# Second attention of a four-layer transformer kernel: a group of four score blocks is one head pair with both query tiles, with zero products in its first waits

## The chip, the cores and the metric

One Trainium2 chip; the kernel runs on all 8 of its cores. Cores work in pairs on one of four batch elements: each core holds all 256 tokens of its element in its own order (its own half first) up to the last layer, where it finishes its own 128 tokens. Nothing is exchanged between cores. The metric is the device time of one execution in microseconds, that of the slowest core; the time given for a kernel is the median of its runs.

## The reference, cut to what matters

Eight sublayers in a row, each added to the residual x after a layer norm: an FP8 product attention, a bit-linear FFN, an attention over memory with a mixture of 8 experts, the latent attention below, a mixture of 32 experts, a token-routed one of 4, and a last attention with its mixture of 8. The changed one is the latent attention (second attention):

```python
kv_c = kv @ W_kvc                                       # 256 keys x 64
q_c = q @ W_dq                                          # 256 queries x 96
q_nope = (q_c @ W_uq)  -> 16 heads x 128;   q_rope = _rope(q_c @ W_qr)  -> 16 heads x 64
k_nope = kv_c @ W_uk;  v = kv_c @ W_uv;     k_rope = _rope(kv_c @ W_kr)
scores = (q_nope . k_nope + q_rope . k_rope) * scale    # 16 heads x 256 queries x 256 keys
good = (k_ids <= seg_id) & (k_ids >= seg_id - 8)        # a mask by query, the same for all heads
attn = softmax(where(good, scores, -1e30))
out = (attn . v) @ W_o
x = x + out
```

## The kernel before

Every engine has its own program; they meet in semaphores only, and each engine takes its instructions in order. PSUM has 8 banks of 512 float32 columns. The latent attention works in the absorbed form: `Aq` and `Aqr` (made earlier) turn the latent query qcT (96 x 256) into, for each head, 64 rows against the latent keys and 64 rotary rows, so a head's query block is 128 x 256 and all heads share one 128 x 256 key block KT. `Bo` is W_uv and W_o in one.

**Queries.** A head pair hp has a slot hp % 4 in `qs`, `q_hi` and `q_lo`. TensorE fills a PSUM bank with `fill2`: ("own", j, bank) makes the rows of pair j, ("rope", g, bank) the turned rotary rows of pairs 2g and 2g+1. VectorE reads a fill (`read_fill2`, `read_rope`; semaphore q_fill_read), ScalarE reads two of them (`ACT_FILLS`), the two rotary parts are added (`rotate` on VectorE for pairs 0 and 1, L519 on GpSimd for the others; q2_ready), ScalarE makes the rounded high part (L737, L749; q2_hi_ready), and VectorE (`query_lo`, L1820, pairs 0 and 1) or GpSimd (L524) subtracts it for the low part (q2_split). Scores are made in three products of rounded float32: high by high, high by low, low by high. `FIRST_FILLS` are all made ahead of the loop; `FILLS[i]` are made by TensorE and read by VectorE in step i.

**The loop.** The 16 heads x 2 query tiles of 128 queries are 32 score blocks of 128 x 256, in `QUADS` = 8 groups of four. Group i uses banks 0, 1 or 2, 3 (`head_scores`). Before, i = 2g + tt: four heads (pairs 2g and 2g+1) with query tile tt. TensorE's program in step i is written out by hand: scores(i) (L1186, 12 products, after prob(i-2), semaphore attn2_p_ready), the fills of the step, transposes of quad i-2 (L1204), output products of quad i-3 (L1219, with kvc, into a half of bank 6), and from step `Y_FROM` = 5 the products with Bo (L1230) into bank 7. VectorE in step i: `masked(i)` (L1781, four blocks: mask, scale and maximum), then prob(i-1) (L1850, divides all four blocks by their sums), then the reads of the step's fills, then its half of a move of transposed blocks (L1858, late quads). ScalarE in step i: exp(i) (L764, four blocks), the move of quad i-2 (L744), the move of an output oT (L773), and in steps 0, 2, 4 the high parts of the next two pairs (`query_hi`, L737). GpSimd has additions and low parts only (L519, L524), before them two products with the cosines (L512).

`idle_products` (L895) are products of zeros by the identity that write to a bank not in use, 128 x 512 bf16 each. They stand ahead of the turns of layer norms in the kernel before, none of them in this loop. L1387 is the first instruction of a layer norm, so two of them delimit a stage. L1162 and L1165 are the fills' products, L1794 and L1807 their reads. The third attention (L1257 to L1314) is near the end of the kernel and uses `masked` too.

Of the kernel before, what the change touches and what calls it, by code (L numbers as in the profile page):

```python
# [25 lines left out]
T = S  # L26
# [100 lines left out]

FILLS = {0: (("own", 4, 4), ("own", 5, 5)), 1: (("rope", 2, 7),), 2: (("own", 6, 7),), 3: (("own", 7, 7),), 4: (("rope", 3, 7),)}
FIRST_FILLS = (("own", 0, 4), ("rope", 0, 7), ("own", 1, 5), ("own", 2, 2), ("own", 3, 3), ("rope", 1, 6))
ALL_FILLS = FIRST_FILLS + tuple(f for i in sorted(FILLS) for f in FILLS[i])  # L130
# [34 lines left out]
def build(nc, a, out):  # L165
    ctx = ExitStack()
    with ctx:
# [65 lines left out]
        ET = [big([P, 8, P]) for _ in range(2)]  # L233
        oT = [big([P, 8, P]) for _ in range(NT)]
        Wq3, Wk3 = (big([P, KD, H3 * HP3]) for _ in range(2))
# [216 lines left out]
        def _(pool):  # L452
# [62 lines left out]
            for g in range(1, PAIRS // 2):  # L515
                pool.wait_ge(sem("q_fill_read"), fills_read(next(f for f in ALL_FILLS if f[:2] == ("rope", g))))
                for hp in (2 * g, 2 * g + 1):
                    q1, q2 = (q[KVC:P, :, :] for q in qs[hp % 4])
                    G.tensor_tensor(q1, q1, q2, ALU.add).then_inc(sem("q2_ready"), 1)  # L519

                pool.wait_ge(sem("q2_ready"), 2 * g + 2)
                for hp in (2 * g, 2 * g + 1):
                    pool.wait_ge(sem("q2_hi_ready"), hp + 1)
                    G.tensor_tensor(q_lo[:, hp % 4, :, :], qs[hp % 4][0], q_hi[:, hp % 4, :, :].bitcast(F32), ALU.subtract  # L524
                                    ).then_inc(sem("q2_split"), 1)
                pool.wait_ge(sem("q2_split"), 2 * g + 2)
# [21 lines left out]
        def _(act):  # L548
# [183 lines left out]
            def query_hi(g):  # L732
                for hp in (2 * g, 2 * g + 1):
                    act.wait_ge(sem("q2_ready"), hp + 1)
                    if hp >= 4:
                        act.wait_ge(sem("attn_s_ready"), NT * (hp - 4) // 2 + NT)
                    A.copy(q_hi[:, hp % 4, :, :], qs[hp % 4][0]).then_inc(sem("q2_hi_ready"), 1)  # L737
# [19 lines left out]
            for i in range(QUADS + 3):  # L757
# [12 lines left out]
                if 0 <= p < QUADS:  # L770
                    g, tt = p // 2, p % 2
                    act.wait_ge(sem("attn_o_done"), p + 1)
                    A.copy(oT[tt][:, 2 * g:2 * g + 2, :].rearrange("p j t -> p (j t)"), ps[:, 6, tt * T:(tt + 1) * T]  # L773
                           ).then_inc(sem("attn2_oT_ready"), 1)
# [105 lines left out]
        def _(pe):  # L880
            def turn_xn(name, tiles=NT):


                for t in range(tiles):
                    pe.wait_ge(sem("xn_ready"), XN_TILES[name] + t + 1)
                    for k in range(KD):
                        ins = pe.transpose(ps[:, 6 - k, t * P:(t + 1) * P], xn[:, t, k * P:(k + 1) * P], ident[:, :])
                        if t == tiles - 1:
                            ins.then_inc(sem("xn_turned"), 1)

            def idle_products(name):

                bank, n = IDLE[name]
                for _ in range(n):
                    pe.matmul(ps[:, bank, :], ident16[:, :], zero16[:, :], start=True, stop=True)  # L895

# [276 lines left out]
            for i in range(QUADS + 4):  # L1173
                if i < QUADS:
                    tt, g = i % 2, i // 2
                    if i == 1:

                        pe.wait_ge(sem("q_own_saved"), len(ACT_FILLS))
                    if i >= 2:
                        pe.wait_ge(sem("attn2_p_ready"), i - 1)  # L1180
                    for h in range(4):
                        o = head_scores(i, h)
                        if tt == 0 and h % 2 == 0:
                            pe.wait_ge(sem("q2_split"), 2 * g + h // 2 + 1)
                        for j, (q, k) in enumerate(((q_hi, KT_hi), (q_hi, KT_lo), (q_lo, KT_hi))):
                            ins = pe.matmul(o, q[:, (2 * g + h // 2) % 4, h % 2, tt * P:(tt + 1) * P], k[:, :],  # L1186
                                            start=(j == 0), stop=(j == 2))
                    ins.then_inc(sem("attn_s_ready"), 1)
# [19 lines left out]
                if 0 <= p < QUADS:  # L1208
                    tt = p % 2
                    pe.wait_ge(sem("attn_et_act"), p + 1)  # L1210
                    if p >= SHARE_FROM:
                        pe.wait_ge(sem("attn2_et_dve"), p - SHARE_FROM + 1)
                    if p >= 1:
                        pe.wait_ge(sem("attn2_oT_ready"), p)
                    turned = ET[tt].rearrange("p (h c) t -> p h c t", c=KD)
                    for e in range(2):
                        o = ps[e * KVC:(e + 1) * KVC, 6, tt * T:(tt + 1) * T].rearrange("p (j t) -> p j t", t=P)
                        for c in range(KD):
                            ins = pe.matmul(o, kvc[:, c, :], turned[:, e::2, c, :], start=(c == 0), stop=(c == KD - 1))  # L1219
                    ins.then_inc(sem("attn_o_done"), 1)  # L1220
# [4 lines left out]
                for p in range(i - 3) if i == Y_FROM else range(i - 4, i - 3):  # L1225
                    if i >= Y_FROM and p < QUADS:
                        tt = p % 2
                        pe.wait_ge(sem("attn2_oT_ready"), p + 1)
                        for k in (p // 2 * 2, p // 2 * 2 + 1):
                            ins = pe.matmul(ps[:, 7, tt * D:(tt + 1) * D], oT[tt][:, k, :], Bo[:, k, :], start=False,  # L1230
                                            stop=False, skip_group_check=True)
                        ins.then_inc(sem("attn2_y_ready"), 1)
# [147 lines left out]
        def _(dve):  # L1380
# [396 lines left out]
            def masked(i, left_out, scale):  # L1777

                for h in range(4):
                    score = head_scores(i, h)  # L1780
                    ins = V.tensor_tensor_reduce(out=score, in0=score, in1=left_out, scale=-scale, scalar=-3.0 * NEG, op0=ALU.add,  # L1781
                                                 op1=ALU.min, accum_out=nmx[:, i % 2, h:h + 1])
# [4 lines left out]

            def read_rope(j, bank, hps):
                for hp in hps:
                    if hp >= 4:  # L1790
                        dve.wait_ge(sem("q2_ready"), hp - 3)
                    for h in range(2):
                        rows = slice(h * R2, (h + 1) * R2)
                        ins = V.tensor_tensor(qs[hp % 4][1][KVC:P, h, :], ps[rows, bank, hp % 2 * S:(hp % 2 + 1) * S],  # L1794
                                              qsin[rows, :], ALU.mult)
                        if (hp, h) != (2 * j + 1, 1):
                            ch.do(ins)
# [37 lines left out]
            dve.wait_ge(sem("q_filled"), ALL_FILLS.index(rope1) + 1)  # L1835
            read_rope(1, rope1[2], (2,))
            query_lo(1)
            read_rope(1, rope1[2], (3,)).then_inc(sem("q_fill_read"), 1)
            for i in range(QUADS + 2):
                if i < QUADS:  # L1840
                    dve.wait_ge(sem("attn_s_ready"), i + 1)
                    masked(i, out01[:, i % 2, :], SCALE2)
                p = i - 1
                if 0 <= p < QUADS:
# [3 lines left out]
                    if p >= 4:  # L1848
                        dve.wait_ge(sem("attn_e_turned"), p - 3)
                    V.tensor_tensor(E[p % 4], quad_scores(p), ersum[:, p % 2, :].unsqueeze(2).to_broadcast([P, 4, S]), ALU.mult  # L1850
                                    ).then_inc(sem("attn2_p_ready"), 1)
                for f in FILLS.get(i, ()):
                    read_fill2(f)
# [51 lines left out]
            def row_max3(i):  # L1905
                dve.wait_ge(sem("attn_s_ready"), QUADS + i + 1)
                masked(i, causal01[:, :], SCALE3)

# [168 lines left out]
```

## Time and profile before

| what | value |
|---|---|
| time, median of 3 runs | 321.09 us (319.29 to 344.86) |
| the profiled execution's own time | 322.36 us |
| its span on the slowest core, core 2 | 320.5 us |
| spans of the eight cores | 314.1 to 320.5 us |
| TensorE busy, share of the span | 275.5 us, 86% |
| VectorE busy | 194.0 us, 61% |
| ScalarE busy | 175.8 us, 55% |
| GpSimd busy | 146.5 us, 46% |
| chain of waits, by engine | PE 63%, DVE 17%, ACT 7%, issue 5%, DMA 3%, POOL 3% |
| granted TensorE clock in 40 slices, tenths | 9989799999997799999999999999999995999999 |

PE is TensorE's matmuls, PEld its weight loads, DVE VectorE, ACT ScalarE, POOL GpSimd. A share of busy time is a mean over stages with different limits. The second attention lies in slices 11 to 19 of the 40 (8 us each).

### The profile page before, as it was taken

Reading aid. Unit: us, or ns where it says so; the run is one execution under the profiler, and the core shown is the slowest. Engines: PE = TensorE matmul, PEld = TensorE weight load, DVE = VectorE, ACT = ScalarE, POOL = GpSimd, SP = SyncE. Lnnn points to the kernel's source line nnn. Section 1 sums busy time; section 2 is a strip of 40 time slices with the busy share of each in tenths; the row PEclk is TensorE's granted clock in tenths of the full one; section 3 lists DMA queues with packets and bytes.
Section 4 is the critical chain, followed back from the end, with each engine's and each line's share of the span. In section 5 each row is a group of like instructions: output and inputs, shape, how many; then the busy total and the mean of one; then the engine's idle time right before and its main releaser. Section 6 shows DMA issues by size and latency. Waiting matters only on the chain.

```text
span 320.5 us, 5148 instructions; the slowest of 8 cores (314.1 to 320.5 us)
## 1 busy us (share of the span) xinstructions
PE 275.5 (86%) x1768; PEld 222.2 (69%) x1776; DVE 194.0 (61%) x507; ACT 175.8 (55%) x427; POOL 146.5 (46%) x141
## 2 busy tenths in 40 slices
PE   1178898989987789999888999998988978899996
PEld 0134755879855677866677999986966856588885
DVE  4787577976648668582737765574656973542121
ACT  1597556745214647575684666632754752476651
POOL 2000004578306342605097898851928400089970
PEclk9989799999997789999999999999999995999999
DMA  6999920267920000000136564447047000787400
GB/s 165 236 298 329 297 113 1 59 189 197 287 75 2 0 0 2 3 0 2 49 107 190 149 174 157 132 131 265 2 143 250 3 0 0 187 302 250 150 0 16
DMA packets 13564, 39.36 MB, mean 123 GB/s; under 512 B 2603, under 2 KB 4139, under 8 KB 13323
## 3 DMA queue, kind: packets, MB, share of 16 engines
q1 hardware_dynamic: 13539, 39.04, 40.5%
q8 instruction: 14, 0.23, 0.3%
q14 instruction: 11, 0.09, 0.1%
HBM read 38.90 MB, written 0.13 MB: 122 GB/s over the span
## 4 chain that ended last, share of the span: by engine, by line
PE 63%; DVE 17%; ACT 7%; issue 5%; DMA 3%; POOL 3%; SPq 1%; DVEq 0%
PE ps L1093 13%; PE ps L1107 7%; PE ps L1344 7%; PE ps L1186 5%; PE ps L1360 4%; DMA big<-in_w3T 3%; PE ps L1269 2%; PE ps L1230 2%; DVE ps L1781 2%; PE ps L1292 2%; PE ps L1257 2%; PE ps L895 2%; POOL rounded L463 2%; PE ps L1219 2%; DVE big L1850 2%
## 5 line engine op out<-in xcount | busy, mean ns | idle before, releaser
L463 POOL TENSOR_TENSOR rounded<-raw,rounded 128x512 fp32r<-128x512 f32 (+1 forms) x43 | 51.1, 1191 | 37.6 <-ACT rounded L557 37.6
L1093 PE MATMUL ps<-x_hi,rounded 128*128 128x256 f32 x312 | 52.3, 290 | 2.1 <-POOL rounded L463 1.5
L457 POOL TENSOR_TENSOR rstd<-rtmp,neghalf 128x2 f32<-128x2 f32 (+1 forms) x10 | 6.8, 682 | 87.2 <-DVE rtmp L1399 63.4
L1093 PEld LDWEIGHTS ps<-x_hi,rounded 128*128 128x128 f32 x312 | 42.9, 191 | 3.3 <-POOL rounded L463 1.3
L1107 PE MATMUL ps<-rounded 128*128 128x256 f32 x258 | 37.2, 285 | 1.4 <-ACT rounded L692 0.7
L1107 PEld LDWEIGHTS ps<-rounded 128*128 128x128 f32 x258 | 33.5, 191 | 2.3 <-issue 1.9
L704 ACT ACTIVATE big<-ps 128x256 f32<-128x256 f32 x43 | 16.6, 387 | 31.3 <-PE ps L1093 31.2
L469 POOL TENSOR_TENSOR rounded<-raw,rounded 128x256 fp32r<-128x256 f32 x43 | 31.8, 740 | 3.1 <-ACT rounded L563 3.1
L1093 PE MATMUL ps<-x_lo,rounded 128*128 128x256 f32 x156 | 31.5, 283 | 0.0
L557 ACT CAST rounded<-raw 128x512 fp32r<-128x512 f32 (+1 forms) x43 | 25.3, 593 | 0.0
L1093 PEld LDWEIGHTS ps<-x_lo,rounded 128*128 128x128 f32 x156 | 24.3, 191 | 0.1
L539 POOL TENSOR_TENSOR rounded<-big,rounded 128x1024 fp32r<-128x1024 f32 x10 | 23.5, 2379 | 1.2 <-ACT rounded L800 1.2
L1963 DVE SCALAR_TENSOR_TENSOR small<-ps,cw,small 128x256 f32<-128x256 f32 x16 | 7.7, 484 | 26.2 <-ACT small L868 26.1
L895 PE MATMUL ps<-zero,ident 128*128 128x512 bf16 x84 | 22.4, 416 | 0.7 <-issue 0.3
L1344 PE MATMUL ps<-rounded,x_hi 128*128 128x512 f32 x64 | 22.2, 431 | 0.1
L1186 PE MATMUL ps<-KT_hi,rounded 128*128 128x256 f32 x64 | 16.7, 339 | 6.3 <-DVE big L1850 4.0
L764 ACT ACTIVATE ps<-ps,nmx 128x256 f32<-128x256 f32 x32 | 14.3, 446 | 12.6 <-DVE nmx L1781 12.5
L1750 DVE CAST rounded<-ps 128x512 fp32r<-128x512 f32 (+1 forms) x18 | 12.2, 677 | 13.8 <-PE ps L1107 13.5
L1744 DVE TENSOR_TENSOR ps<-ps,big 128x512 f32<-128x512 f32 (+1 forms) x18 | 12.2, 677 | 12.5 <-PE ps L932 8.7
L1781 DVE CUSTOM_DVE_ANT_0 ps<-ps,out 128x256 f32<-128x256 f32 x32 | 12.8, 454 | 10.8 <-PE ps L1186 10.7
L1186 PEld LDWEIGHTS ps<-KT_hi,rounded 128*128 128x128 f32 x64 | 12.6, 226 | 8.9 <-DVE big L1850 5.9
L563 ACT CAST rounded<-raw 128x256 fp32r<-128x256 f32 x43 | 18.0, 418 | 0.0
(309 smaller groups left out, 619.8 us busy)
## 6 DMA issues: line engine op xcount, KB each, us to landing
raw<-in_moe_w SPq DMA_DIRECT2D x35, 384.0 KB, 3.6
big<-in_moe_w SPq DMA_DIRECT2D x10, 768.0 KB, 7.5
raw<-in_moe_w SPq DMA_DIRECT2D x6, 768.0 KB, 7.9
big<-in_Wo SPq DMA_DIRECT2D x1, 2048.0 KB, 15.5
raw<-in_moe_w SPq DMA_DIRECT2D x8, 256.0 KB, 2.7
big<-in_WuqT SPq DMA_DIRECT2D x1, 768.0 KB, 12.9
big<-in_w1T SPq DMA_DIRECT2D x1, 704.0 KB, 8.2
big<-in_w3T SPq DMA_DIRECT2D x1, 704.0 KB, 10.8
```

The costliest lines, as they stand in the source:

```text
L463: G.tensor_tensor(gate_lo[n % GATE_SLOTS][:, 0:width], raw[:, n % RAW, 0:width], gate_hi[n % GATE_SLOTS][:, 0:width].bitcast(F32), ALU.sub ...
L469: G.tensor_tensor(down_lo[n % DOWN_SLOTS], raw[:, n % RAW, gate_width(n):chunk_width(n)], down_hi[n % DOWN_SLOTS].bitcast(F32), ALU.subtra ...
L539: G.tensor_tensor(gu4_lo[u % SPLIT4], unit_parts(u)[0], gu4_hi[u % SPLIT4].bitcast(F32), ALU.subtract).then_inc(sem("gu4_split"), 1)
L557: A.copy(gate_hi[n % GATE_SLOTS][:, 0:width], raw[:, n % RAW, 0:width]).then_inc(sem("gate_hi_made"), 1)
L563: A.copy(down_hi[n % DOWN_SLOTS], raw[:, n % RAW, gate_width(n):chunk_width(n)]).then_inc(sem("down_hi_made"), 1)
L704: ins = A.activation(kept_sg[:, c % KEPT, :], ps[:, bank, 0:T], ACT.Silu)
L895: pe.matmul(ps[:, bank, :], ident16[:, :], zero16[:, :], start=True, stop=True)
L1093: ins = pe.matmul(ps[:, c % GU_BANKS, j * T:(j + 1) * T], w[j][:, k, :], v[:, k, :], start=(i == 0), stop=(i == len(passes) - 1))
L1107: ins = pe.matmul(ps[:, 7, t * D:(t + 1) * D], h[i % 2][:, at:at + P], w, start=False, stop=False, skip_group_check=True)
L1186: ins = pe.matmul(o, q[:, (2 * g + h // 2) % 4, h % 2, tt * P:(tt + 1) * P], k[:, :], start=(j == 0), stop=(j == 2))
L1344: ins = pe.matmul(ps[:, u % SLOT_BANKS4, :], v[:, k, 0:P], w[u % SPLIT4][:, k, :], start=(i == 0), stop=(i == len(passes) - 1))
L1781: ins = V.tensor_tensor_reduce(out=score, in0=score, in1=left_out, scale=-scale, scalar=-3.0 * NEG, op0=ALU.add, op1=ALU.min, accum_out=nm ...
```

## The change

Quad i is now head pair i with both query tiles: block h of the four is head h % 2 of the pair and tile h // 2. The slots of `oT` become one per quad, and the mask depends on h. TensorE waits for one more split pair per quad, not for two more every second quad. Ahead of scores(1) it makes 4 zero products into bank 7, ahead of scores(2) 8 into bank 6, each behind a wait that the bank has been read. VectorE reads only half of the fill rope 1 ahead of its loop (semaphore rope2_read); the low part of pair 1 and the other half come behind masked(0). The fill own 5 is read in step 1 instead of step 0. GpSimd's additions for pairs 2 and 3 wait for their own halves of the read.

```diff
+FILLS_TO_READ = {**FILLS, 0: FILLS[0][:1], 1: FILLS[0][1:] + FILLS[1]}
...
-        oT = [big([P, 8, P]) for _ in range(NT)]
+        oT = [big([P, NT, P]) for _ in range(QUADS)]
...
             for g in range(1, PAIRS // 2):
-                pool.wait_ge(sem("q_fill_read"), fills_read(next(f for f in ALL_FILLS if f[:2] == ("rope", g))))
                 for hp in (2 * g, 2 * g + 1):
+                    if hp == 2:
+                        pool.wait_ge(sem("rope2_read"), 1)
+                        pool.wait_ge(sem("q2_ready"), 2)
+                    else:
+                        pool.wait_ge(sem("q_fill_read"), fills_read(next(f for f in ALL_FILLS if f[:2] == ("rope", g))))
                     q1, q2 = (q[KVC:P, :, :] for q in qs[hp % 4])
                     G.tensor_tensor(q1, q1, q2, ALU.add).then_inc(sem("q2_ready"), 1)
 
                 pool.wait_ge(sem("q2_ready"), 2 * g + 2)
+                pool.wait_ge(sem("q2_split"), 2 * g)
...
                     if hp >= 4:
-                        act.wait_ge(sem("attn_s_ready"), NT * (hp - 4) // 2 + NT)
+                        act.wait_ge(sem("attn_s_ready"), hp - 3)
...
-                    g, tt = p // 2, p % 2
                     act.wait_ge(sem("attn_o_done"), p + 1)
-                    A.copy(oT[tt][:, 2 * g:2 * g + 2, :].rearrange("p j t -> p (j t)"), ps[:, 6, tt * T:(tt + 1) * T]
+                    A.copy(oT[p].rearrange("p j t -> p (j t)"), ps[:, 6, p % 2 * T:(p % 2 + 1) * T]
...
-            def idle_products(name):
-
-                bank, n = IDLE[name]
+            def zero_products(bank, n):
+
                 for _ in range(n):
                     pe.matmul(ps[:, bank, :], ident16[:, :], zero16[:, :], start=True, stop=True)
+
+            def idle_products(name):
+
+                zero_products(*IDLE[name])
...
                 if i < QUADS:
-                    tt, g = i % 2, i // 2
                     if i == 1:
 
                         pe.wait_ge(sem("q_own_saved"), len(ACT_FILLS))
+                    if i == 2:
+                        pe.wait_ge(sem("q_fill_read"), fills_read(("rope", 1, 6)))
+                        zero_products(6, 8)
                     if i >= 2:
                         pe.wait_ge(sem("attn2_p_ready"), i - 1)
+                    if i == 1:
+                        pe.wait_ge(sem("q_fill_read"), fills_read(("rope", 0, 7)))
+                        zero_products(7, 4)
+                    pe.wait_ge(sem("q2_split"), i + 1)
                     for h in range(4):
-                        o = head_scores(i, h)
-                        if tt == 0 and h % 2 == 0:
-                            pe.wait_ge(sem("q2_split"), 2 * g + h // 2 + 1)
+                        o, tt = head_scores(i, h), h // 2
                         for j, (q, k) in enumerate(((q_hi, KT_hi), (q_hi, KT_lo), (q_lo, KT_hi))):
-                            ins = pe.matmul(o, q[:, (2 * g + h // 2) % 4, h % 2, tt * P:(tt + 1) * P], k[:, :],
+                            ins = pe.matmul(o, q[:, i % 4, h % 2, tt * P:(tt + 1) * P], k[:, :],
                                             start=(j == 0), stop=(j == 2))
...
-                        tt = p % 2
                         pe.wait_ge(sem("attn2_oT_ready"), p + 1)
-                        for k in (p // 2 * 2, p // 2 * 2 + 1):
-                            ins = pe.matmul(ps[:, 7, tt * D:(tt + 1) * D], oT[tt][:, k, :], Bo[:, k, :], start=False,
+                        for tt in range(NT):
+                            ins = pe.matmul(ps[:, 7, tt * D:(tt + 1) * D], oT[p][:, tt, :], Bo[:, p, :], start=False,
                                             stop=False, skip_group_check=True)
...
-            def read_rope(j, bank, hps):
+            def read_rope(j, bank, hps, last=None):
+                last = 2 * j + 1 if last is None else last
...
-                        if (hp, h) != (2 * j + 1, 1):
+                        if (hp, h) != (last, 1):
                             ch.do(ins)
...
-            read_rope(1, rope1[2], (2,))
-            query_lo(1)
-            read_rope(1, rope1[2], (3,)).then_inc(sem("q_fill_read"), 1)
+            read_rope(1, rope1[2], (2,), 2).then_inc(sem("rope2_read"), 1)
             for i in range(QUADS + 2):
                 if i < QUADS:
                     dve.wait_ge(sem("attn_s_ready"), i + 1)
-                    masked(i, out01[:, i % 2, :], SCALE2)
+                    masked(i, lambda h: out01[:, h // 2, :], SCALE2)
...
-                for f in FILLS.get(i, ()):
+                if i == 0:
+                    query_lo(1)
+                    read_rope(1, rope1[2], (3,)).then_inc(sem("q_fill_read"), 1)
+                for f in FILLS_TO_READ.get(i, ()):
                     read_fill2(f)
```

## Rows read from the trace of the kernel before

Windows in rows 2, 3 and 9 read: window, us, busy us with instruction counts of PE, PEld, DVE, ACT, POOL, then granted clock, DMA share, GB/s.
Timelines read: start, us, engine, line, operation, operands, count, and in brackets the idle time before it with its releaser.

**Rows 1.** List of cores: span, mean granted clock of TensorE.
```profile
core 2: 320.5 us, clock 0.963
...
core 6: 317.6 us, clock 0.973
```

**Rows 2.** Busy times, the second attention's stage: cores 2, 6, 4 in turn.
```profile
86.57:152.43 65.86, 57.39 (x327) 43.99 (x328) 42.24 (x118) 34.95 (x100) 23.44 (x19) 0.92 0.06 19
...
84.10:147.42 63.32, 55.09 (x329) 41.46 (x328) 42.22 (x118) 34.97 (x100) 23.41 (x19) 0.97 0.06 20
...
84.31:146.08 61.77, 53.46 (x327) 40.30 (x328) 42.05 (x118) 34.91 (x100) 23.41 (x19) 1.00 0.08 27
```

**Rows 3.** Busy times and clock by stretch of that stage, core 2.
```profile
98.50:100.90 2.40, 0.06 (x2) 0.01 (x1) 2.27 (x5) 1.69 (x2) 1.79 (x2) 0.90 0.02 7
100.90:107.70 6.80, 6.80 (x25) 6.08 (x26) 3.82 (x12) 3.17 (x11) 3.17 (x3) 0.53 0.00 0
...
111.00:114.20 3.20, 3.17 (x14) 3.14 (x15) 1.79 (x5) 0.65 (x4) 1.27 (x2) 0.52 0.00 0
```

**Rows 4.** TensorE's timeline, core 2: first scores, zero products.
```profile
21.69 4.22 PE L895 MATMUL ps<-zero,ident 128*128 128x512 bf16 x11
...
97.61 0.35 PE L1186 MATMUL ps<-KT_hi,rounded 128*128 128x256 f32 x1
...
152.45 2.32 PE L895 MATMUL ps<-zero,ident 128*128 128x512 bf16 x10
```

**Rows 5.** Chain of waits in the stage, core 2: start, us, what.
```profile
100.10 0.75 DVE rounded L1820
...
102.54 3.41 PE ps L1162 x8
...
109.75 1.24 DVE big L1850
...
111.03 2.94 PE ps L1186 x12
...
117.15 1.72 PE ps L1186 x12
...
121.88 1.70 PE ps L1186 x12
```

**Rows 6.** VectorE's timeline, core 2: reads of the fills.
```profile
99.19 0.88 DVE L1794 TENSOR_TENSOR big<-ps,qsin 64x256 f32<-64x256 f32 x2
...
104.34 0.69 DVE L1807 TENSOR_TENSOR big<-ps,qcos 128x512 f32<-128x512 f32 x1
...
111.00 1.79 DVE L1794 TENSOR_TENSOR big<-ps,qsin 64x256 f32<-64x256 f32 x4
```

**Rows 7.** GpSimd's timeline and ScalarE's, core 2: the queries' parts.
```profile
97.09 3.19 POOL L512 TENSOR_TENSOR big<-big,qcos 64x512 f32<-64x512 f32 x2 [8.51 <-ACT big L755]
101.89 2.49 POOL L519 TENSOR_TENSOR big<-big 64x512 f32<-64x512 f32 x2 [1.60 <-DVE big L1794]
107.02 2.51 POOL L524 TENSOR_TENSOR rounded<-big,rounded 128x512 fp32r<-128x512 f32 x2 [2.64 <-ACT rounded L737]
...
104.44 0.45 ACT L764 ACTIVATE ps<-ps,nmx 128x256 f32<-128x256 f32 x1 [3.33 <-DVE nmx L1781]
...
106.25 1.15 ACT L737 CAST rounded<-big 128x512 fp32r<-128x512 f32 x2
```

**Rows 8.** Chain of waits, core 4: scores(2) and scores(3).
```profile
105.79 1.83 PE ps L1186 x12
...
110.80 1.71 PE ps L1186 x12
```

**Rows 9.** Busy times, the third attention's stage: cores 2, 1, 6 in turn.
```profile
237.98:273.85 35.87, 31.41 (x199) 22.89 (x200) 22.92 (x65) 18.14 (x52) 10.67 (x6) 0.90 0.24 80
...
234.03:267.62 33.59, 29.00 (x201) 20.84 (x200) 22.90 (x64) 18.14 (x52) 10.66 (x6) 1.00 0.20 75
...
232.96:269.96 37.00, 32.61 (x201) 23.31 (x200) 22.90 (x65) 18.14 (x52) 10.68 (x6) 0.86 0.18 65
```

More of the change, by code:

```diff
@@ L1208, in _ @@
                 if 0 <= p < QUADS:
-                    tt = p % 2
+                    half = p % 2
                     pe.wait_ge(sem("attn_et_act"), p + 1)
@@ L1214, in _ @@
                         pe.wait_ge(sem("attn2_oT_ready"), p)
-                    turned = ET[tt].rearrange("p (h c) t -> p h c t", c=KD)
+                    turned = ET[half].rearrange("p (h c) t -> p h c t", c=KD)
                     for e in range(2):
-                        o = ps[e * KVC:(e + 1) * KVC, 6, tt * T:(tt + 1) * T].rearrange("p (j t) -> p j t", t=P)
+                        o = ps[e * KVC:(e + 1) * KVC, 6, half * T:(half + 1) * T].rearrange("p (j t) -> p j t", t=P)
                         for c in range(KD):
@@ L1226, in _ @@
                     if i >= Y_FROM and p < QUADS:
-                        tt = p % 2
                         pe.wait_ge(sem("attn2_oT_ready"), p + 1)
-                        for k in (p // 2 * 2, p // 2 * 2 + 1):
-                            ins = pe.matmul(ps[:, 7, tt * D:(tt + 1) * D], oT[tt][:, k, :], Bo[:, k, :], start=False,
+                        for tt in range(NT):
+                            ins = pe.matmul(ps[:, 7, tt * D:(tt + 1) * D], oT[p][:, tt, :], Bo[:, p, :], start=False,
                                             stop=False, skip_group_check=True)
@@ L1780, in masked @@
                     score = head_scores(i, h)
-                    ins = V.tensor_tensor_reduce(out=score, in0=score, in1=left_out, scale=-scale, scalar=-3.0 * NEG, op0=ALU.add,
+                    ins = V.tensor_tensor_reduce(out=score, in0=score, in1=left_out(h), scale=-scale, scalar=-3.0 * NEG, op0=ALU.add,
                                                  op1=ALU.min, accum_out=nmx[:, i % 2, h:h + 1])
@@ L1906, in row_max3 @@
                 dve.wait_ge(sem("attn_s_ready"), QUADS + i + 1)
-                masked(i, causal01[:, :], SCALE3)
+                masked(i, lambda h: causal01[:, :], SCALE3)
             def probs3(p):
```

## The prediction

> **What bounds the kernel now.** I read the list of cores first, then the busy times and the granted clock by stage, then the chain of waits of the stage that the diff touches, and last the timelines of the single engines. The list of cores [rows 1] shows that the time is that of core 2 (320.5 us) and that core 6, with the same program, needs 317.6 us at a higher mean clock. The stage of the second attention, taken from the first statistics of its layer norm to the first ones of the next, lasts 65.86 us on core 2, 63.32 on core 6 and 61.77 on core 4 [rows 2]. The busy times of VectorE in the three are equal (42.24, 42.22, 42.05), and the granted clock is 0.92, 0.97 and 1.00. So 4.09 us of core 2's stage are TensorE's clock and nothing else.
>
> The clock by stretch on core 2 [rows 3] shows where. TensorE has 0.06 us of work between 98.5 and 100.9; from 100.9 to 107.7 it is busy throughout and the mean clock is 0.53, the lower level of 1.2 GHz for nearly all of it. It is again idle before 111.0, and then runs at 0.52 to 114.2. The first gap is 2.3 us long: scores of quad 0 start at 97.61 [rows 4], with head pair 0, and the second half waits for pair 1, whose low part VectorE makes at 100.10 behind two reads. The second gap is some 2 us: scores(2) wait for prob(0), which VectorE does only after masked(1), which waits for the slow scores(1).
>
> The chain [rows 5] then shows the loop that remains once the clock is back: scores(3) start at 117.15, scores(4) at 121.88. One quad costs 4.73 us: 1.72 of scores on TensorE, 1.73 of the masked maxima, 1.24 of the probabilities, and hops. TensorE and VectorE take turns in it. Fills, transposes, exponentials and GpSimd's splits lie beside it. The diff does not shorten this cycle; it changes how the loop is entered.
>
> **The change, part by part.** Times below are core 2's, on the axis of the trace; up to 97.61 nothing differs.
>
> *A group is one head pair.* The counts stay: 12 score products, 8 transposes, 8 output products and 2 products with Bo for each of 8 quads, with the same shapes, and the same VectorE and ScalarE work. The layout costs nothing. What moves is the need: quad 0 needs pair 0 only. All 12 products run from 97.61 at full clock; twelve take 1.72 us with their start and tail [rows 5] and some 1.5 behind other work, so they end at about 99.1. The gap of 2.3 us goes. The fills own 4 and own 5 follow at once; their eight products took 3.41 us at the lower clock [rows 5], so about 1.8 at the higher one: to 101.0.
>
> *VectorE ahead of the loop.* The low part of pair 1 and the second rope read are moved behind masked(0). The read for pair 2 starts at 99.19 and ends at 100.07 [rows 6]. Then masked(0) runs 100.1 to 101.8 instead of 102.7 to 104.3, the low part of pair 1 (0.75 us [rows 5]) to 102.5, the read of pair 3 (0.88, as the row of the pair-2 read) to 103.4, and own 4 (0.69 [rows 6]) to 104.1.
>
> *Zero products.* Ten of them took 2.32 us at full clock with their tail [rows 4], 0.215 us each. Four (0.9 us) run from 101.0 to 101.9, inside the wait for pair 1's low part at 102.5; eight (1.7 us) inside the wait for prob(0), below. They cost nothing as long as the clock is up; the cover is the wait, and what they would cost without it is the rival below. Queued behind the four on TensorE are scores(1), behind the eight scores(2); the waits put before them are for rope reads; the first lies ahead of pair 0's low part, the second ends at 103.4, early enough.
>
> *Scores(1)* run 102.5 to 104.25, the rope-2 fill to 105.1, eight zero products to 106.9. Masked(1) runs 104.3 to 106.0 and prob(0) to 107.25. Scores(2) start at 107.3 instead of 111.03 [rows 5].
>
> *GpSimd and ScalarE for pair 2.* GpSimd's two additions (2.49 us the pair [rows 7], 1.25 each) are split by the new waits: pair 2 from 100.3 to 101.6, pair 3 from 103.4 to 104.7. ScalarE ends exp(0) 1.8 us after its maxima, at 103.6 (before: 104.44 to 106.25 [rows 7]), and copies pair 2 to 104.2, pair 3 to 105.3. GpSimd subtracts pair 2 by 105.9, pair 3 by 107.2 (2.51 the pair [rows 7]). Scores(2) need pair 2 only, 1.4 us early, so the wait for prob(0) is the later one. The old order would have needed 107.2 for both as well, so splitting the waits is cover, not gain.
>
> *VectorE in step 1.* Here the change adds to the path. After prob(0) VectorE now reads own 5 (0.69) and rope 2 (1.79 [rows 6]) before masked(2): 107.2 to 109.7, while scores(2) end at 109.0. Own 5 used to be read in a wait of step 0. So masked(2) is 0.65 us late. It ends at 111.35, prob(1) at 112.6, and scores(3) start at 112.65, against 117.15: 4.5 us earlier. Queued behind the own-6 fill, which waits for that rope read to 109.7, are the transposes of quad 0; they end at 111.6, and ScalarE asks for them after exp(2), at 113.2.
>
> *From there on* all waits stand as before. Pair 4 is split by 116.0 (copy after exp(2) and the move of quad 0, 114.1 to 114.7, then 1.27 on GpSimd) and needed at 117.4. The Bo products in step 5 and the last quads keep their order. The stage becomes 65.86 - 4.5 = 61.4 us.
>
> The check is core 4, which had the same idle stretches but kept its clock: its scores(2) and (3) start at 105.79 and 110.80 [rows 8], 26.5 us after its stage's start for the latter, where core 2's take 30.6 and my schedule for it 26.1. So of the 4.5 us only 0.4 is a better order (the first gap goes, the reads in step 1 take most of it back) and 4.1 is clock. The gain exists on cores whose clock fell; core 4 gains 0.4. On core 6 it is 63.32 - 61.4 = 1.9, since only one of its gaps cost it clock. By these numbers core 2 ends at 316.0, core 6 at 315.7, so no other core takes back much.
>
> The stages behind start 4.5 us earlier and are bound by TensorE and by their own chains; the weights of the next mixture already lie in their buffers, so I cost them at nothing. With one exception, the clock of the third attention: its stretch lasts 35.87 us at 0.90 on core 2 and 33.59 at 1.00 on core 1 [rows 9]. It may fall differently once all is moved: up to 2.3 us gained, and about 1.1 lost (on core 6 the stretch lasts 37.00 us at 0.86 [rows 9]). I take 0 for the likeliest.
>
> GpSimd's two products with the cosines took 3.19 us from 97.1, with VectorE busy beside it, and the two additions of the same shape 2.49 [rows 7]. The Trainium skill, SBUF — State Buffer, on ports, says that a VectorE instruction with two SBUF inputs and a GpSimd one exclude each other on a shared port pair. By that rule the moved low part of pair 1, at 101.8, must miss GpSimd's addition of pair 2, which ends at 101.6; if it doesn't, scores(1) come up to 1.25 us later, and the sum is -3.3 instead of -4.5. The two rows agree with the rule; whether the addition is missed only the trace after can tell.
>
> **Rivals.** (a) *The clock falls all the same* on the slowest core. For it: in the third attention it falls [rows 9] with gaps that are no longer than about 1 us, and I leave gaps of 0.6 and 1.1 us after scores(2), where the transposes lie too. Against it: core 4 went through all the same waits, the long ones too, at 1.00 [rows 2], and core 2 is at full clock in scores(3) and (4) with such gaps between [rows 5]. The price is one slow scores (2.94 against 1.72 [rows 5]) and part of a fill or of a second one: 1.2 to 3. That gives a gain of 1.5 to 3.3, so 319.1 to 320.9 on the profiled execution.
> (b) *Zero products in the way: slower.* If the clock is already low at 101.0, the fills last to 102.8, the four products to 104.5, scores(1) to 107.4, rope 2 to 109.2, the eight products 3.4 us more to 112.6, scores(2) to 115.5, and scores(3) start at 118.5: 1.3 us later than before, 323.7. That zero products don't hold the clock by themselves is seen at the kernel's start, where eleven took 4.22 us [rows 4]. It decides once the eight end after prob(0), at 107.3: 0.4 us of slack at full clock. Against it: up to 98.5 the clock is up (0.90 is the mean of the gap itself [rows 3]), it fell only behind the gap that is removed, and now TensorE works on to 101.0.
> (c) *No change of time*: the core that then ends last got no relief, as a clock that falls longer in the third attention takes the place. Core 6 ends at 315.7 by my sum; its third attention would have to lose 4 us more, beyond anything that the eight cores show. It gives 320 to 322.
> (d) *More than the sum*: the third attention keeps its clock too on the slow cores, -4.5 - 2.3, so 315.6 on the profiled execution and 314.3 by the median.
>
> **How the numbers follow.** The profiled execution took 322.36 us for a span of 320.5, and it is 1.27 above the median of 321.09. With 4.5 off it is 317.9; off the median it is 316.6. I predict between the two, 317.2. Chances: forecast (a gain of 3.3 to 5.5) 0.62, (a) 0.14, (b) 0.05, (c) 0.07, (d) and beyond 0.12. The range: the low end takes in (d) by the median, 314.0; the high end takes in most of (a), 320.3. It leaves out (b), most of (c), and the far end of (d). Faster by over 2% means under 314.7, slower over 327.5; about 2% is what a measurement of this kernel can tell from no change. Only (d) reaches the first: 0.13. Nothing that I can price reaches the second; 0.02 for what I don't see. The rest, 0.85, is within 2%.
>
> **What would show it.** Scores(0) as one run of 12 products at 97.6 with nothing idle before its second half; a granted clock of 1.00 from 98 to 115 on all cores; four and eight zero products that end before pair 1's low part and prob(0); scores(3) some 26 us after the stage's first statistics; masked(2) waiting for VectorE's own reads, not for TensorE; a stage of 61.4 us on every core, equal within some tenths; a cycle of 4.7 us after. It is wrong if a core shows the lower clock within the stage, if the eight zero products end later than prob(0), if the split of pair 2 is what scores(2) wait for, or if the stages behind lengthen by what this one gives up.

## The result, and the profile after

The changed kernel takes 317.68 us (median of 20 runs, 314.43 to 319.52), the kernel before 320.16 us beside it (median of 20). The ratio is 0.9919, with a 95% interval of 0.9894 to 0.9944: 2.6 us less, a gain of 0.8%. (The medians are of all executions; the ratios leave out those in the chip's slow state, in which the cores of a die run some per cent longer whatever the kernel.) A later measurement of both kernels on one chip gave 318.78 against 320.37, ratio 0.9943 (0.9906 to 0.9979). The forecast was 317.2 us, from a gain of 4.5 us on the profiled core. The two profiled executions differ by more than that (span 320.5 before, 315.2 after), but over all runs the gain is little more than half of the 4.5 us.

The list of cores of the changed kernel (span, mean granted clock), which answers to [rows 1]:

```profile
core 1: 315.2 us, clock 0.978
core 2: 310.2 us, clock 0.994
...
core 6: 311.5 us, clock 0.995
```

Core 1 now ends last, 5 us behind core 2. But the second attention's stage is equal on the two, and on all eight cores (61.17 to 61.21 us). Busy times and clock of that stage on cores 1, 2 and 6, answering to [rows 2]:

```profile
86.06:147.24 61.18, 55.95 (x341) 41.24 (x340) 41.98 (x118) 35.04 (x100) 23.43 (x19) 1.00 0.05 18
...
83.46:144.64 61.18, 55.94 (x341) 41.23 (x340) 41.96 (x119) 35.02 (x100) 23.45 (x19) 1.00 0.06 18
...
84.64:145.85 61.21, 55.84 (x338) 41.25 (x340) 41.99 (x119) 35.06 (x100) 23.48 (x19) 1.00 0.06 18
```

The granted clock is 1.00 on each, where it was 0.92, 0.97 and 1.00. This is the step on which the whole sum rested, 61.4 us forecast and 61.2 measured. TensorE's timeline on core 2 shows how the loop is entered; its stage starts at 83.46, so 3.11 us are to be added for comparison with [rows 4]:

```profile
94.48 0.35 PE L1198 MATMUL ps<-KT_hi,rounded 128*128 128x256 f32 x1
...
95.98 1.89 PE L1170 MATMUL ps<-qcT,absorbed 96*128 96x256 f32 x8
97.71 1.03 PE L899 MATMUL ps<-zero,ident 128*128 128x512 bf16 x4
99.27 0.39 PE L1198 MATMUL ps<-KT_hi,rounded 128*128 128x256 f32 x1 [0.53 <-DVE rounded L1833]
...
101.67 1.89 PE L899 MATMUL ps<-zero,ident 128*128 128x512 bf16 x8
103.98 0.39 PE L1198 MATMUL ps<-KT_hi,rounded 128*128 128x256 f32 x1 [0.42 <-DVE big L1861]
...
109.42 0.39 PE L1198 MATMUL ps<-KT_hi,rounded 128*128 128x256 f32 x1 [1.02 <-DVE big L1861]
```

The twelve products of scores(0) run as one stretch from 94.48 into the fills. The four zero products fit into the wait and leave 0.53 us of it; the eight leave 0.42, with 0.6 and 0.4 forecast. Scores(3) start at 109.42, 25.96 us after the stage's start; 26.1 was forecast, and it was 30.6. VectorE's timeline on the same core, then GpSimd's, which answer to [rows 6, 7]:

```profile
98.53 0.69 DVE L1833 TENSOR_TENSOR rounded<-big,rounded 128x512 fp32r<-128x512 f32 x1
...
103.84 0.68 DVE L1820 TENSOR_TENSOR big<-ps,qcos 128x512 f32<-128x512 f32 x1
104.55 1.78 DVE L1807 TENSOR_TENSOR big<-ps,qsin 64x256 f32<-64x256 f32 x4
106.37 0.43 DVE L1793 CUSTOM_DVE_ANT_0 ps<-ps,out 128x256 f32<-128x256 f32 x1
...
97.24 1.26 POOL L524 TENSOR_TENSOR big<-big 64x512 f32<-64x512 f32 x1
100.20 1.28 POOL L524 TENSOR_TENSOR big<-big 64x512 f32<-64x512 f32 x1 [1.70 <-DVE big L1807]
101.56 2.49 POOL L530 TENSOR_TENSOR rounded<-big,rounded 128x512 fp32r<-128x512 f32 x2
```

Own 5 and rope 2 are read from 103.84 to 106.33, and masked(2) follows at 106.37, while scores(2) ended at 105.7: VectorE's own reads make masked(2) 0.65 us late, as the prediction has it. The chain of waits, answering to [rows 5], has the loop that was left alone:

```profile
99.27 1.71 PE ps L1198 x12
...
108.14 1.24 DVE big L1861
...
109.42 1.72 PE ps L1198 x12
...
114.14 1.72 PE ps L1198 x12
```

It is 109.42 to 114.14, 4.72 us a quad (4.73 before).

So the stage did what was forecast. The 5 us between core 1 and core 2 come from other stages. Busy times and clock, in pairs: the first mixture's stage (from its layer norm's first statistics) on cores 1 and 2, the second mixture's on cores 0 and 1, the third attention's on cores 1 and 2:

```profile
48.40:86.06 37.66, 34.79 (x257) 30.77 (x256) 27.19 (x63) 19.34 (x53) 24.03 (x25) 0.95 0.50 144
...
47.37:83.46 36.09, 33.23 (x257) 29.59 (x256) 27.18 (x64) 19.33 (x53) 24.03 (x25) 1.00 0.52 150
...
145.29:213.07 67.78, 64.25 (x485) 60.34 (x486) 40.78 (x90) 39.05 (x104) 46.53 (x49) 0.95 0.49 143
...
147.24:213.06 65.82, 61.69 (x487) 57.49 (x486) 40.78 (x89) 38.92 (x104) 46.47 (x49) 1.00 0.50 143
...
232.75:268.62 35.87, 31.48 (x201) 22.89 (x200) 22.91 (x65) 18.14 (x52) 10.68 (x6) 0.90 0.24 74
...
230.16:263.73 33.57, 28.99 (x201) 20.83 (x200) 22.89 (x64) 18.12 (x52) 10.67 (x6) 1.00 0.20 72
```

Each pair is the same work. Where the clock is 0.95 or 0.90 the stage is 1.6, 2.0 and 2.3 us longer. The first and the third of these make 3.9 of the 5.0 us between cores 1 and 2; another 1.0 lies ahead of the first mixture, whose stage starts at 48.40 and 47.37. The diff touches none of it, apart from the shared function for the masked maxima.

### The profile page after: what moved, and what is told of

Same layout as the page of the kernel before. It is cut to its first block, busy times and chain, and to the rows that moved or that the text cites. A ratio compares the mean times of both kernels' runs of the same rounds, so it can differ in the third digit from the quotient of the medians.

```text
span 315.2 us, 5184 instructions; the slowest of 8 cores (310.2 to 315.2 us)
## 1 busy us (share of the span) xinstructions
PE 275.3 (87%) x1788; PEld 220.1 (70%) x1788; DVE 193.6 (61%) x507; ACT 175.6 (56%) x427; POOL 146.4 (46%) x141
## 4 chain that ended last, share of the span: by engine, by line
PE 62%; DVE 16%; ACT 8%; issue 5%; POOL 3%; DMA 3%; SPq 1%; DVEq 0%
PE ps L1101 14%; PE ps L1115 8%; PE ps L1355 7%; PE ps L1371 4%; DMA big<-in_w3T 3%; PE ps L1198 3%; PE ps L1280 2%; DVE ps L1793 2%; PE ps L1241 2%; PE ps L910 2%; PE ps L1303 2%; PE ps L1268 2%; POOL rounded L464 2%; PE ps L1231 2%; ACT big L617 2%
## 5 line engine op out<-in xcount | busy, mean ns | idle before, releaser
L458 POOL TENSOR_TENSOR rstd<-rtmp,neghalf 128x2 f32<-128x2 f32 (+1 forms) x10 | 6.8, 680 | 85.1 <-DVE rtmp L1410 61.3
L899 PE MATMUL ps<-zero,ident 128*128 128x512 bf16 x104 | 26.9, 406 | 0.0
L899 PEld LDWEIGHTS ps<-zero,ident 128*128 128x128 bf16 x104 | 10.4, 105 | 12.1 <-issue 2.6
L545 POOL TENSOR_TENSOR rounded<-raw,rounded 128x1024 fp32r<-128x1024 f32 x6 | 14.5, 2422 | 6.2 <-ACT rounded L805 6.1
```

Of the source, the lines that this page charges most:

```text
L545: G.tensor_tensor(gu4_lo[u % SPLIT4], unit_parts(u)[0], gu4_hi[u % SPLIT4].bitcast(F32), ALU.subtract).then_inc(sem("gu4_split"), 1)
```

## Experiments

Each kernel's stage of the second attention is given over its eight cores, since that is what tells the theories apart; a single time of an execution does not.

**The kernel before, again.** No edit.

> The kernel before once more, for a second profile. Theory C (the cores draw their slow stretches by chance, stage by stage): the second attention's stage again differs from core to core between 61.8 and 66 us with a mean near 64, but other cores are the long ones, and the slowest core of the chip need not be one of them. Rival (the profiled execution was typical): the slowest core again has 65.9 us in this stage, 4.1 us of them by the clock.

Spans, then the second attention's stage on cores 4 and 5 and the first mixture's and the third attention's on core 5:

```profile
core 4: 319.6 us, clock 0.963
core 5: 317.7 us, clock 0.973
```

```profile
85.76:151.64 65.88, 57.51 (x329) 44.03 (x328) 42.24 (x118) 34.91 (x100) 23.43 (x19) 0.92 0.08 24
...
85.65:147.46 61.81, 53.56 (x329) 40.31 (x328) 42.06 (x119) 34.96 (x100) 23.43 (x19) 1.00 0.10 32
...
48.04:85.65 37.61, 34.75 (x257) 31.04 (x256) 27.19 (x63) 19.35 (x53) 24.04 (x25) 0.95 0.47 121
...
233.02:270.11 37.09, 32.70 (x201) 23.39 (x200) 22.90 (x65) 18.14 (x52) 10.67 (x6) 0.86 0.18 67
```

The stage took 61.76 to 65.88 us, mean 62.66 (64.02 in the first profile); one core drew the long form that three had had. It was again the core that ended last, as the rival has it. But with 61.2 us in the stage it would have ended at 314.9, and core 5, which had drawn low clocks in two other stages, at 317.1. The chip's gain would have been 319.6 - 317.1 = 2.5 us. The same replacement in the first profile, core by core, gives 320.5 to 315.8, 4.7 us. So the chip's gain need not be what the profiled core loses: that much of theory C holds, from two profiles.

**No zero products.**

```diff
-                        zero_products(6, 8)
-                        zero_products(7, 4)
```

> The changed kernel without its 12 zero products, all else kept. Theory A (the zero products are what holds TensorE's clock in the waits): the gaps ahead of scores(1) and scores(2) are then about 1.5 and 2.2 us, the granted clock falls to the lower level behind them on some cores, and the second attention's stage, 61.2 us on all eight cores with them, is 61.2 where it does not fall and 62 to 64 where it does; the time lies 1 to 2 us above that of the changed kernel. Theory B (the removal of the first gap by the new order is enough, the zero products are idle weight): the stage is 61.2 us on all cores and the time that of the changed kernel.

318.75 us, ratio to the kernel before 0.9962 (0.9931 to 0.9993). The stage was 61.24 to 61.30 on three cores, 61.94 to 61.98 on three and 62.65 on two, mean 61.87. Core 0's stage, core 1's, TensorE's two waits on core 1 and the fill after scores(2), and last scores(2) on core 3, from its chain of waits:

```profile
84.24:145.48 61.24, 53.20 (x327) 40.02 (x328) 42.00 (x118) 35.06 (x100) 23.48 (x19) 1.00 0.07 26
...
85.34:147.99 62.65, 55.88 (x329) 42.51 (x328) 41.99 (x118) 35.15 (x100) 23.46 (x19) 0.95 0.05 17
...
101.26 0.36 PE L1196 MATMUL ps<-KT_hi,rounded 128*128 128x256 f32 x1 [1.49 <-DVE rounded L1831]
105.99 0.36 PE L1196 MATMUL ps<-KT_hi,rounded 128*128 128x256 f32 x1 [2.20 <-POOL rounded L530]
...
108.35 2.08 PE L1170 MATMUL ps<-qcT,absorbed 96*128 96x256 f32 x4 [0.52 <-DVE big L1805]
...
107.66 2.91 PE ps L1196 x12
```

Both theories were too simple. The clock still falls, on five of eight cores, but only behind the second wait, the one of 2.20 us. Behind the first, 1.49 us, scores(1) took 1.7 us on all eight. On three cores scores(2) are slow (2.91 us instead of 1.7), which costs 0.7 us. On the two others, core 1 among them, scores(2) still run at nearly full speed, and the fill (2.08 us instead of 1.13), the transposes and scores(3) behind them are slow, which costs 1.4 us. Neither is near 4.1. The zero products are worth 0.7 us in the mean over the cores.

**The kernel before with zero products alone.** Before scores(2) as in the changed kernel, and in the middle of scores(0):

```diff
                         o = head_scores(i, h)
+                        if i == 0 and h == 2:
+                            pe.wait_ge(sem("q_fill_read"), fills_read(("rope", 0, 7)))
+                            zero_products(7, 9)
```

> The kernel before with zero products alone: 9 in the wait for pair 1's low part in the middle of scores(0), 8 ahead of scores(2); grouping, reads and waits as before. Theory A: the clock stays up in the stage on all cores and it takes 61.8 us, as on core 4 of the kernel before, so of the stage's 4.7 us at most 0.6 is order; the time is within 0.6 us of the changed kernel's. Rival (the order of the work is what matters): the stage stays between 62 and 66 us on some cores, and the time lies near that of before.

```profile
86.59:148.39 61.80, 57.24 (x346) 41.91 (x345) 42.03 (x119) 34.94 (x100) 23.46 (x19) 1.00 0.07 28
```

61.79 to 61.84 us on all eight cores at a clock of 1.00 (core 3 is shown). This kernel has the old grouping, reads and waits, so the clock accounts for the stage down to 61.8 and the order for 0.6 us. Its time is 319.24 us, ratio 0.9961 (0.9934 to 0.9988). By the medians and ratios that is over 1 us from the changed kernel's, not the 0.6 expected, though the intervals of the two ratios just overlap. In the first mixture, the second and the third attention the clock was low on three, two and four of its profiled cores.

**The new grouping alone.** VectorE's and the fills' order as before, no zero products:

```diff
+            query_lo(1)
+            read_rope(1, rope1[2], (3,)).then_inc(sem("q_fill_read"), 1)
             for i in range(QUADS + 2):
...
-                if i == 0:
-                    query_lo(1)
-                    read_rope(1, rope1[2], (3,)).then_inc(sem("q_fill_read"), 1)
-FILLS_TO_READ = {**FILLS, 0: FILLS[0][:1], 1: FILLS[0][1:] + FILLS[1]}
+FILLS_TO_READ = FILLS
```

> The new grouping alone: quads are head pairs, but VectorE makes the low part of pair 1 and reads all of rope 1 ahead of its loop, own 5 is read in step 0, and there are no zero products. At full clock scores(2) would start some 0.5 us later than in the changed kernel and the stage take 61.2 to 61.7 us. Theory A: TensorE's gap ahead of scores(2) is then about 4 us, the clock falls behind it on most cores, and the stage takes 62.5 to 64 us there. Theory B: 61.2 to 61.7 us on all cores.

```profile
106.77 0.55 PE L1196 MATMUL ps<-KT_hi,rounded 128*128 128x256 f32 x1 [4.04 <-DVE big L1861]
```

TensorE waited 4.04 us ahead of scores(2) (core 3), the clock fell on all eight cores behind it (scores(2) took 2.9 us on each), and yet the stage took only 62.26 to 62.34 us, less than theory A has. 318.57 us, ratio 0.9944 (0.9916 to 0.9973). The cost of a low clock is what work falls under it: here scores(2), a fill and on some cores the transposes, while before, on core 2, it was half of scores(0), two fills, most of scores(1) and then scores(2). The parts do not add up. From 63.3 us (mean of the 16 cores profiled of before) the grouping alone comes to 62.3, the grouping with the new order of the reads to 61.9, zero products alone to 61.8, all together to 61.2. Zero products are the largest single part.

**Own 5 read in step 0.**

```diff
-FILLS_TO_READ = {**FILLS, 0: FILLS[0][:1], 1: FILLS[0][1:] + FILLS[1]}
+FILLS_TO_READ = FILLS
```

> The changed kernel with own 5 read in step 0 again. The prediction's step says that its move to step 1 costs 0.65 us (masked(2) waits for VectorE's reads). If that is a true cost of the move, the stage shortens by about 0.6 us to 60.6. Rival: in step 0 the read would delay masked(1) and with it prob(0) by 0.5 us, and rope 2's read would still end at the same point, so the stage stays at 61.2 within 0.1.

```profile
83.19:144.15 60.96, 55.92 (x341) 41.21 (x340) 41.88 (x119) 35.05 (x100) 23.45 (x19) 1.00 0.07 23
...
105.90 0.43 DVE L1793 CUSTOM_DVE_ANT_0 ps<-ps,out 128x256 f32<-128x256 f32 x1
```

60.96 to 61.02 us on all cores: 0.2 us less, nearer to the rival. The second line is the start of masked(2) on core 3, 22.71 us into the stage, where it was 22.91 with the move (106.37 less 83.46). Masked(1) starts 0.4 us later in exchange. So the 0.65 us were there to be seen, but undoing the move gives most of them back.

**Twice the zero products.** 8 and 16 for 4 and 8.

> The changed kernel with 8 and 16 zero products for 4 and 8. At 0.215 us each and with a cover of 0.6 us ahead of scores(1) and 0.4 us ahead of scores(2), scores(2) start 1.5 us later and the stage takes 62.0 us on all cores, 0.8 more than with the 12 (the delay of scores(2) is partly hidden by VectorE's reads). Rival: if the waits hide all of them, it stays at 61.2; if nothing hides them, 61.2 + 12 x 0.215 = 63.8.

Its zero products on core 3, the stage on core 1, then a late stretch of core 1 and the same of core 2:

```profile
97.59 1.89 PE L899 MATMUL ps<-zero,ident 128*128 128x512 bf16 x8
...
101.62 3.62 PE L899 MATMUL ps<-zero,ident 128*128 128x512 bf16 x16
...
86.02:147.79 61.77, 57.75 (x353) 42.49 (x352) 42.00 (x118) 35.07 (x100) 23.44 (x19) 1.00 0.06 21
276.00:314.00 38.00, 38.00 (x161) 31.53 (x160) 8.65 (x15) 19.79 (x40) 26.76 (x12) 0.81 0.38 122
...
276.00:314.00 38.00, 36.56 (x180) 30.24 (x178) 9.57 (x17) 20.46 (x42) 28.40 (x12) 1.00 0.37 126
```

The stage took 61.75 to 61.77 on all cores, 0.6 longer; 0.8 was worked out. Of 2.6 us more of zero products 2.0 were hidden. (Its one time, 321.48, and the clock of 0.81 are spoken of at the end.)

**One of the two groups at a time.** The 8 without the 4, and the 4 without the 8.

> The changed kernel with the 8 zero products ahead of scores(2) and without the 4 ahead of scores(1). The gap ahead of scores(1) is then about 1.5 us. If that gap matters to the clock, some cores show more than 61.2 us in the stage; if only the longer wait ahead of scores(2) does, all show 61.2.

> The changed kernel with the 4 zero products ahead of scores(1) and without the 8 ahead of scores(2). The gap ahead of scores(2) is then about 2 us. If it is the one that lets the clock fall, the stage varies between 61.2 and 62.7 us from core to core as without any; if the 4 are enough, it is 61.2 on all.

The stage of core 4 in the first, of core 3 in the second:

```profile
83.82:145.06 61.24, 55.02 (x337) 40.83 (x336) 41.99 (x118) 35.06 (x100) 23.45 (x19) 1.00 0.08 27
```

```profile
83.76:145.64 61.88, 55.44 (x333) 41.84 (x332) 41.99 (x118) 35.03 (x100) 23.45 (x19) 0.97 0.07 21
```

With the 8 alone all cores had 1.00 and 61.24 to 61.28. With the 4 alone three cores had 61.2 and five 61.88 to 61.91. The wait ahead of scores(2) is the one that has to be filled; the 4 are worth at most 0.08 us. Their single times were 315.21 and 318.91.

**Zero products in other stages.** With own 5 in step 0, and first

```diff
                     turn_cw(name)
+                    zero_products(7, 7)
                     for i in range(3):
```

in the wait of 1.7 us for the turned weights of the first two mixtures, then also 4, 2 and 3 in waits of the third attention (outputs of quad 1, turns of quad 2, projection of quad 1). The expectations count the first mixture from the second of its layer norm's first two statistics: their 35.2 and 36.8 us are the 36.1 and 37.7 of this text.

> The changed kernel with own 5 read in step 0 and 7 zero products in the wait of 1.7 us for the turned weights of the first and second mixture. If the idle 1.7 us are what lets the clock fall there, the stages of 35.2 and 65.8 us no longer show 36.8 and 67.8 on some cores, the mean over the cores falls by 0.6 to 1 us against the changed kernel and the time is 316 to 317; if not, the time is that of the changed kernel less 0.2, and both stages still vary.

> The same with 9 zero products more in three waits of the third attention. If these waits are what lets the clock fall there, its stretch is 33.6 us on all cores, and the time 315 to 316; if not, it stays between 33.6 and 37.0 from core to core and the time is as without them, or up to 0.5 us longer where the products stand in the way.

The first took 315.42 us, ratio 0.9881 (0.9829 to 0.9933); the second 314.24, ratio 0.9826 (0.9769 to 0.9884), each from 6 runs and somewhat below what was expected. Then both the changed kernel and the second version once more on one chip:

> The changed kernel once more, beside the version with own 5 in step 0 and 16 zero products more, on one chip. If the cores draw the slow stretches of the other stages by chance, the second attention's stage is 61.2 us on all eight cores again, its time 317.7 within 1, and the first mixture (35.2 or 36.8), the second (65.8 to 67.9) and the third attention (33.6 to 37.0) differ from core to core.

> The version with own 5 in step 0, 7 zero products in the weights' wait of the first two mixtures and 9 in the third attention, a second time. It should take 314.2 us within 1, 2 to 4 us less than the changed kernel of the same call, with 61.0, 35.2 and 33.6 us in the three stages on all cores. If its first result was a draw, it lies within 1 us of the changed kernel.

318.78 us, ratio 0.9943 (0.9906 to 0.9979), against 314.95, ratio 0.9849 (0.9809 to 0.9888). The changed kernel had 61.17 to 61.23 in the stage on all cores again. Its first mixture took 36.1 us on all eight cores this time, against what was expected: one profile without a long form proves little. The spans of two of the version's cores, 4 and its last, 7, then on core 4 the first mixture, the second attention and the third, and on core 5 the second mixture:

```profile
core 4: 310.3 us, clock 1.000
...
core 7: 314.0 us, clock 0.995
...
47.51:83.60 36.09, 34.74 (x264) 30.18 (x263) 27.20 (x63) 19.34 (x53) 24.06 (x25) 1.00 0.53 137
...
83.60:144.60 61.00, 55.94 (x341) 41.24 (x340) 41.91 (x118) 35.01 (x100) 23.47 (x19) 1.00 0.07 26
...
230.15:263.73 33.58, 30.94 (x210) 21.67 (x209) 22.91 (x65) 18.11 (x52) 10.69 (x6) 1.00 0.20 74
...
145.49:211.81 66.32, 64.36 (x494) 59.56 (x493) 40.80 (x90) 39.11 (x104) 46.50 (x49) 0.97 0.47 139
```

In the 24 cores profiled with the zero products in the mixtures none had the long form of the first mixture (37.6), of the second (67.4 and more) or of the third attention (35.7 and more). Of 88 profiled without them, in the changed kernel, the variants and the kernel before, 23, 15 and 37 had. The second mixture still showed up to 66.5 on some cores, and the clock still falls early in the kernel. The third attention was 33.6 us on all eight cores of the first version too, which has no zero products there, so what the 9 are worth is open.

## Why the prediction was right, and where it was wrong

- *The bound*: right. The stage's spread was TensorE's clock. The kernel before with zero products alone, 61.8 on all cores, shows it without any reordering.
- *The entry into the loop*: right within 0.3 us at each point (the starts of scores(1), scores(2) and scores(3), the slack of both groups of zero products), and the stage within 0.2.
- *No other core takes back much*: this is the step that failed. The sum used 4.5 us, what core 2 lost in the one profile, as the chip's gain; 2.6 were measured. The time is that of the slowest core, so it is the largest of eight sums of stages, and in several of these stages a core may or may not meet the low clock. Taking one such loss away lowers the largest sum by less than the loss, since another core, slow elsewhere, is next. The mean over the cores is steadier. With both kernels on one chip it fell from 315.2 to 313.2 us, 2.0, and the stage's mean over the 16 cores profiled of before, 63.3, less 61.2 is 2.1.
- *How near the number came*: luck. The forecast of 317.2 started from 321.7, between the profiled execution and the median of three; that is 1.6 above the 320.16 of 20 runs. Its gain was 2.0 too large (2.5 by the two medians). The two errors nearly cancel and leave 0.5 us. The gain itself lies outside the 3.3 to 5.5 us that the prediction gave its forecast. It lies in the band of rival (a), whose mechanism, a low clock in this stage, no core of the changed kernel shows.
- *Zero products*: "they cost nothing as long as the clock is up" was right. The prediction did not ask whether both groups were needed. The 8 hold the clock; the 4 do next to nothing. The slower rival's trigger, a low clock at 101, never came.
- *"It fell only behind the gap that is removed"*: wrong for the kernel before already. The prediction's own rows have a clock of 0.52 behind the second gap too [rows 3], with scores(2) taking 2.94 us [rows 5], and 5 of the 16 cores profiled of before show it. The new order keeps this gap, and the 8 zero products are what holds the clock in it.
- *Own 5 in step 1*: the wait is as worked out, 0.65 us, but as a cost of the move it is wrong: 0.2.
- *Splitting GpSimd's waits*: GpSimd's low parts start at 101.56 and the first ends about 1.2 us ahead of scores(2); without zero products the trace names it, on all eight cores, as the last thing that scores(2) waited for. Cover, but thin.
- *The port pair*: the first addition ends at 98.50 and VectorE's low part starts at 98.53, right behind masked(0), and takes 0.69 us. They miss each other by 0.03 us, so the shared ports of the Trainium skill, SBUF — State Buffer, did not come to bear.
- *Rival (d)*, the third attention keeps its clock, did occur on six of eight profiled cores, seven in the second profile, against one and three before. With the new grouping and 8 or more zero products ahead of scores(2) it was 32 of 40 cores over five profiles; with the grouping but without them it was 11 of 24. That speaks against stages that are drawn one by one: what is done in this stage may reach the third attention. Likewise 14 of the 15 cores with a long second mixture kept the clock in the third attention, against 37 of the other 73. What ties the stages together no run shows, so how much of the gain comes from there is open.

## What to carry to other kernels

A loss that one core shows in one profile is what that core met in that execution. Before it is put into a sum, list the stage over all cores, replace it on each and take the new maximum; the mean over the cores is the steadier forecast. Idle waits of TensorE are best judged by the work that comes next. Moving the wait to where less work follows it gave 1.0 us (63.3 to 62.3), the order of reads that shortens it from 4.0 to 2.2 us another 0.4, and 8 zero products in that one wait made the stage the same on every core (61.3).

## What the runs showed of the hardware

The same waits on eight cores gave stages of 61.8 to 65.9 us: whether the clock falls behind an idle stretch of TensorE differs from core to core. It fell around the stretch of 2.3 us in the middle of scores(0) on 8 of 16 cores, behind one of 2.2 us ahead of scores(2) on 10 of 16 (without zero products, and with the 4 alone), behind one of 4.0 us on 8 of 8, and behind one of 1.5 us on none of 16. The Trainium skill, TensorE: Matmul & The Clock Gate, Part 1, says that the gate's observation runs freely, not from the kernel's start; the unequal outcome of equal waits agrees with that.

In the kernel with twice the zero products cores 0 and 1 ran at 0.81 of full clock from 276 us on, while core 2, at the same point of the kernel, had 1.00, and core 3 too; cores 4 and 5 showed it in the kernel with the grouping alone. The Trainium skill, TensorE: Matmul & The Clock Gate, Part 1, tells of a peak-current limit at 13/16 that takes a whole die. Here two of its four cores had it and the others did not, and the measurement decides. The time of 321.48 us is that of such a core; the second attention lies ahead of the low stretch in both profiles.
